# First adjacency tile in two transfers, its product with branch 0 as plain float32, and one fewer long warm-up

**Profile.** The page is one execution under the profiler, slowest core; times in us unless marked ns, Lnnn a source line. Parts: engine busy times, 40 slices in busy tenths (PEclk is TensorE's granted clock), DMA queues, the critical chain, the costliest instruction groups (busy, mean ns, idle before and its releaser), DMA issues.

```text
span 405.9 us, 5313 instructions
## 1 busy us (share of the span) xinstructions
PE 401.0 (99%) x1851; PEld 333.5 (82%) x1851; DVE 228.1 (56%) x320; ACT 198.4 (49%) x265; POOL 19.5 (5%) x27
## 2 busy tenths in 40 slices
PE   8999999999999999999999999999999999999996
PEld 5888888888888888888888888888888888888885
DVE  4887674842748335582556815568066580666432
ACT  5876476523674145740466405763066720757044
POOL 0002000010000100010000200002000020000100
PEclk9999999999999999999999999999999999999999
DMA  7999855770657508484174832648335682440100
GB/s 252 416 406 414 357 208 189 245 241 0 232 182 263 203 1 264 148 297 168 36 269 142 300 130 69 241 163 300 106 106 204 206 298 64 143 170 0 53 0 26
DMA packets 23530, 76.24 MB, mean 188 GB/s; under 512 B 2976, under 2 KB 3744, under 8 KB 23520
## 3 DMA queue, kind: packets, MB, share of 16 engines
q1 hardware_dynamic: 22032, 71.97, 50.6%
q0 software_dynamic: 1200, 3.93, 2.7%
q10 hardware_dynamic: 288, 0.20, 0.2%
HBM read 73.99 MB, written 2.10 MB: 187 GB/s over the span
## 4 chain that ended last, share of the span: by engine, by line
PE 98%; DVE 1%; ACT 0%; issue 0%; ACTq 0%
PE agg L585 26%; PE agg L583 25%; PE agg L584 25%; PE merged L669 3%; PE agg L618 3%; PE agg L628 3%; PE agg L623 3%; PE layer L660 2%; PE layer L657 2%; PE layer L656 2%; PE agg L710 1%; PE agg L600 0%; PE layer L688 0%; PE agg L604 0%; PE agg L609 0%; PE merged L677 0%
## 5 line engine op out<-in xcount | busy, mean ns | idle before, releaser
L583 PE MATMUL agg<-adj_hi,x_hi 128*128 128x512 f32 (+1 forms) x464 | 179.8, 388 | 0.0
L584 PE MATMUL agg<-adj_lo,x_hi 128*128 128x512 f32 (+1 forms) x464 | 178.8, 385 | 0.0
L585 PE MATMUL agg<-adj_hi,x_lo 128*128 128x512 f32 (+1 forms) x464 | 178.8, 385 | 0.0
L424 DVE TENSOR_TENSOR adj_lo<-adj_raw,adj_hi 128x1024 fp32r<-128x1024 f32 (+1 forms) x128 | 149.9, 1216 | 34.4 <-ACT adj_hi L275 33.1
L275 ACT ACTIVATE adj_hi<-adj_raw 128x1024 fp32r<-128x1024 f32 (+1 forms) x128 | 126.6, 1047 | 18.9 <-PE agg L585 12.2
L583 PEld LDWEIGHTS agg<-adj_hi,x_hi 128*128 128x128 f32 x464 | 87.2, 188 | 17.5 <-ACT agg L361 0.2
L584 PEld LDWEIGHTS agg<-adj_lo,x_hi 128*128 128x128 f32 x464 | 87.2, 188 | 17.5
L585 PEld LDWEIGHTS agg<-adj_hi,x_lo 128*128 128x128 f32 x464 | 87.1, 188 | 17.4
L431 DVE TENSOR_TENSOR h_lo<-agg,h_hi 128x512 fp32r<-128x512 f32 x15 | 10.4, 692 | 83.3 <-ACT h_hi L302 83.3
L302 ACT ACTIVATE h_hi<-agg 128x512 fp32r<-128x512 f32 x15 | 9.0, 599 | 94.2 <-PE agg L585 94.2
L438 DVE TENSOR_TENSOR h_lo<-h,h_hi 128x512 fp32r<-128x512 f32 x30 | 20.8, 692 | 37.4 <-ACT h L309 37.4
(11 more groups left out here) (87 smaller groups left out, 192.0 us busy)
## 6 DMA issues: line engine op xcount, KB each, us to landing
adj_raw<-adj_tiles SPq DMA_DIRECT2D x125, 512.0 KB, 4.6
x_raw<-x_units SPq DMA_DIRECT2D x15, 256.0 KB, 6.1
resid<-x POOLq DMA_DIRECT2D x8, 256.0 KB, 4.0
out<-normed POOLq DMA_DIRECT2D x7, 256.0 KB, 2.4
adj_raw<-adj_tiles SPq DMA_DIRECT2D x6, 256.0 KB, 4.6
w_raw<-w_in_out SPq DMA_DIRECT2D x1, 512.0 KB, 6.7
x_raw<-x_units ACTq DMA_DIRECT2D x1, 128.0 KB, 3.4
x_raw<-x_units SPq DMA_DIRECT2D x1, 128.0 KB, 3.1
```

Source lines behind the costliest of these rows:

```text
L424: nc.vector.tensor_tensor(adj_lo[:, u % RING, start:], adj_raw[:, u % RING, start:], adj_hi[:, u % RING, start:].bitcast(F32), ALU.subtrac ...
L583: nc.tensor.matmul(agg[s][:, at], xh, ah, start=kt == 0, stop=False, skip_group_check=goes_on)
L584: nc.tensor.matmul(agg[s][:, at], xh, al, start=False, stop=False, skip_group_check=goes_on)
L585: mm = nc.tensor.matmul(agg[s][:, at], xl, ah, start=False, stop=stop, skip_group_check=goes_on)
```

**Old kernel.**

| what | value |
|---|---|
| time, median of 3 runs | 407.8 us (407.67 to 407.96) |
| profiled execution, its own time | 407.47 us |
| its span | 405.9 us |
| TensorE (PE) busy | 401.0 us, 99% |
| VectorE (DVE) busy | 228.1 us, 56% |
| ScalarE (ACT) busy | 198.4 us, 49% |
| TensorE's share of the chain that ended last | 98% |
| HBM traffic over the span | 187 GB/s mean |

**Task.**

```python
def _cxin_conv(x, a, eps, W, b):          # a: 4096x4096, x: 4096x128, W: 3x128x128
    ax = a @ x
    h = ax + (1.0 + eps[0]) * ax
    for i in range(3):
        h = relu(h @ W[i].T + b[i])
    return h
out1 = _cxin_conv(x,  adj, eps1, W1, b1)
out2 = _cxin_conv(x2, adj, eps2, W2, b2)
y = concatenate((out1, out2), axis=1) @ Wm.T + bm
out = layernorm(x + y)                    # over the 128 features
```

**Modification.** The first adjacency tile (128x512) is loaded in two transfers, columns 0 to 255 first; the second has a semaphore of its own, for which VectorE waits before it casts the right half. TensorE waits for the raw x tile and the left half, and multiplies them as one plain float32 product into branch 0's accumulator, in place of the three float32r products of that part. The k = 0 step of `first_unit` then does branch 1 over all columns and branch 0 over the right half. The accumulator of branch 0 is started by the last long warm-up, which writes zeros to it. The warm-ups are six long ones and one short one. The fifth load of x, which overwrites the raw x tile, also waits for the float32 product.

```diff
--- before.py
+++ after.py
@@ -39,9 +39,9 @@
     XRING = 4
     SPLITS = LAYERS
     LAST = CHUNKS - 1
-    WARM_UP = 7
+    WARM_UP = 6
     BY_K = 3
-    WARM_UP_SHORT = 3
+    WARM_UP_SHORT = 1
     assert D == P and UNITS % RING == 0 and C * 4 == 2048
 
 
@@ -109,9 +109,11 @@
         adj_loaded = sems("adj_loaded", RING)
         adj_k0_loaded = sems("adj_k0_loaded", BY_K)
         adj_k0_hi = sems("adj_k0_hi", BY_K)
+        adj_first_right_loaded = sem("adj_first_right_loaded")
         adj_first_hi_right = sem("adj_first_hi_right")
         adj_first_lo = sem("adj_first_lo")
         x_first_loaded = sem("x_first_loaded")
+        raw_multiplied = sem("raw_multiplied")
         x_first_hi = sem("x_first_hi")
         x_first_lo = sem("x_first_lo")
         adj_hi_ready = sem("adj_hi_ready")
@@ -204,13 +206,16 @@
 
                 if u >= XRING:
                     sp.wait_ge(x_lo_ready, u - XRING + 1)
+                if u == XRING:
+                    sp.wait_ge(raw_multiplied, 1)
                 k = 1 if u == 0 else 0
                 sp.dma_start(x_raw[:, u % XRING, k:], x_units[u, :, k:]).then_inc(x_loaded[u % XRING], 16)
 
             def load_k0(u):
                 sp.dma_start(adj_raw[:, u, 0:C], adj_tiles[0, u, :, 0, :]).then_inc(adj_k0_loaded[u], 16)
 
-            load_k0(0)
+            sp.dma_start(adj_raw[:, 0, LEFT], adj_tiles[0, 0, :, 0, LEFT]).then_inc(adj_k0_loaded[0], 16)
+            sp.dma_start(adj_raw[:, 0, RIGHT], adj_tiles[0, 0, :, 0, RIGHT]).then_inc(adj_first_right_loaded, 16)
             for u in range(UNITS):
                 load_x(u)
                 if 0 < u < BY_K:
@@ -394,7 +399,7 @@
 
                 dve.wait_ge(x_first_loaded, 16)
                 nc.vector.tensor_copy(x_hi[:, 0], x_raw[:, 0, 0]).then_inc(x_first_hi, 1)
-                dve.wait_ge(adj_k0_loaded[0], 16)
+                dve.wait_ge(adj_first_right_loaded, 16)
                 nc.vector.tensor_copy(adj_hi[:, 0, RIGHT], adj_raw[:, 0, RIGHT]).then_inc(adj_first_hi_right, 1)
                 dve.wait_ge(x_first_hi, 1)
                 nc.vector.tensor_tensor(x_lo[:, 0], x_raw[:, 0, 0], x_hi[:, 0].bitcast(F32), ALU.subtract
@@ -585,8 +590,16 @@
                         mm = nc.tensor.matmul(agg[s][:, at], xl, ah, start=False, stop=stop, skip_group_check=goes_on)
                 return mm
 
+            def parts(k):
+
+                return [(BR1, WHOLE), (BR0, RIGHT)] if k == 0 else [(BR0, WHOLE), (BR1, WHOLE)]
+
             def first_unit():
 
+                pe.wait_ge(x_first_loaded, 16)
+                pe.wait_ge(adj_k0_loaded[0], 16)
+                nc.tensor.matmul(agg[BR0][:, LEFT], x_raw[:, 0, 0, BR0, :], adj_raw[:, 0, LEFT], start=False, stop=False
+                                 ).then_inc(raw_multiplied, 1)
                 for k in range(KU):
                     if k == 0:
                         pe.wait_ge(x_first_hi, 1)
@@ -595,18 +608,18 @@
                     else:
                         pe.wait_ge(x_hi_ready, 1)
                         pe.wait_ge(adj_hi_ready, 1)
-                    for b in range(BRANCHES):
-                        kt, xh, xl, ah, al = operands(b, 0, k, WHOLE)
-                        nc.tensor.matmul(agg[b][:, :], xh, ah, start=k == 0, stop=False)
+                    for b, at in parts(k):
+                        kt, xh, xl, ah, al = operands(b, 0, k, at)
+                        nc.tensor.matmul(agg[b][:, at], xh, ah, start=k == 0 and b == BR1, stop=False)
                     pe.wait_ge(*((x_first_lo, 1) if k == 0 else (x_lo_ready, 1)))
-                    for b in range(BRANCHES):
-                        kt, xh, xl, ah, al = operands(b, 0, k, WHOLE)
-                        nc.tensor.matmul(agg[b][:, :], xl, ah, start=False, stop=False)
+                    for b, at in parts(k):
+                        kt, xh, xl, ah, al = operands(b, 0, k, at)
+                        nc.tensor.matmul(agg[b][:, at], xl, ah, start=False, stop=False)
                 for k in range(KU):
                     pe.wait_ge(*((adj_first_lo, 1) if k == 0 else (adj_lo_ready, 1)))
-                    for b in range(BRANCHES):
-                        kt, xh, xl, ah, al = operands(b, 0, k, WHOLE)
-                        nc.tensor.matmul(agg[b][:, :], xh, al, start=False, stop=False)
+                    for b, at in parts(k):
+                        kt, xh, xl, ah, al = operands(b, 0, k, at)
+                        nc.tensor.matmul(agg[b][:, at], xh, al, start=False, stop=False)
 
             def unit_by_parts(u):
 
@@ -706,8 +719,9 @@
 
 
             pe.wait_ge(warm_ready, 1)
-            for _ in range(WARM_UP):
+            for _ in range(WARM_UP - 1):
                 nc.tensor.matmul(agg[BR1_RIGHT][:, :], warm[:, 0:P], warm[:, :], start=True, stop=True)
+            nc.tensor.matmul(agg[BR0][:, :], warm[:, 0:P], warm[:, :], start=True, stop=False)
             for _ in range(WARM_UP_SHORT):
                 nc.tensor.matmul(layer[BR0][:, 0:P], warm[:, 0:P], warm[:, 0:P], start=True, stop=True)
             first_unit()
```

**Forecast.** TensorE was taken to bound the kernel throughout; 0.8 of a product less to do at 5.33 us would gain 0.18 us, part of it perhaps lost to later DMA issues, giving 407.6 us (407.2 to 408.2).

**Effect.** Run time stayed within half a per cent, up by 0.41%.

The kernel after takes 409.14 us (median of 22 runs, 408.27 to 412.27), beside 407.93 us for the kernel before measured with it (22 runs, 407.53 to 408.72). The ratio is 1.0041, with a 95% interval of 1.003 to 1.0053: slower by 1.2 us.

A forecast was written before the change was run, and what follows sets the result against it.

The forecast's parts named there:

- may eat a part: DMA queue at the start: second transfer delays later issues by about 0.43 us, which may take part of the 0.18 us gain.
- some 0.4 us free: Unit 1's second high part: ready at 8.68 us, its product started near 9.1, so some 0.4 us free.
- TensorE's own part: Start of unit 0: short warm-up ends near 4.25 us, float32 product runs from near 4.45 to near 5.33.
- 0.88 was forecast: Float32 product in unit 0: two records, 0.22 us each, 0.44 for both, 0.88 us at half speed.
- The forecast gain of 0.18 us: Unit 0 on TensorE: 10.5 products left at 5.33 us against 11.3 before; 0.8 of a product, 0.18 us.
- The strongest way to a slower kernel: TensorE idles some 0.2 us before real work; if full speed comes 3 us later, 409.1 us; slower overall 0.08.

**Why the prediction was wrong.**

Forecast was 407.6 us (407.2 to 408.2), no difference that counts; measured were 409.14 us beside 407.93, slower by 0.41% (0.3 to 0.53%). The change split the first adjacency load in two, replaced three products by one float32 product, and cut the warm-ups.

**The main cause.** The extra transfer at the head of the DMA queue delays the next adjacency tile (k = 1 of unit 0), and TensorE waits for it. After the change that tile was issued at 2.38 in place of 1.92 us and first used at 7.72 in place of 5.16 us; TensorE stood idle for 1.96 us, and unit 1 started 1.85 us later, which is all but 0.05 us of the longer span. With the split alone, nothing changed on TensorE, the kernel took 408.92 us beside 408.07 of the kernel before. With all but the split it took 408.12 (ratio 1.0, 0.9989 to 1.0011). With the tile whole and one more transfer of 8 bytes behind it, 408.58 beside 407.99. (The 1.85 us are from one profiled execution, slower than the median; the medians lie 1.2 us apart.)

**The step that failed.** The prediction said that the second transfer pushes later issues back by about 0.43 us and that this "may eat a part", with some 0.4 us free. The issue was pushed back as said (0.46 us). The failed step is the one from issue to landing: it took the landing to move by as much as the issue. It moved by 2.56 us after the change, and by 1.30 us for an issue only 0.30 us later when a transfer of 8 bytes was added to the kernel before.

What the runs show in its place is a step by order: in the profiles of all eight kernels (before, after and six variants) the first four transfers landed 2.3 to 3.6 us after their issue and the fifth after 3.7 to 5.3. The extra transfer makes the k = 1 tile, fourth before, the fifth. The rows of the kernel before could have told as much. Its own fifth transfer, issued at 2.38 us, took 4.2 us; a k = 1 tile in its place would land near 6.6 us and let its products start near 7.4 in place of 6.79 us (an estimate from those rows, with 0.64 us for the cast and 0.16 for the hand-overs), 0.6 us later. With 8 bytes added in one row and in 128 rows they started at 7.24 and 7.46 us; after the change at 8.50.

The prediction also looked at the wrong tile. It read the slack from the second tile of unit 1. The first to run short is the k = 1 tile of unit 0: before, its high part was ready at 5.16 + 0.63 = 5.79 us and its products came at 6.79 us; with 0.14 us from the end of the cast to the product, 0.86 us was free. That would have covered 0.46 us, and doesn't cover 2.56.

**What held.** TensorE's own part went about as forecast, from an earlier start. The first real product, the float32 one, began at 4.09 us, not 4.45, since the first x tile landed early too (cast at 4.01 in place of 4.38 us). Its price was rightly sized: from its start to that of the low x products at 5.70 us are 1.61 us, in which it and one and a half high x high products ran. At 0.45 us for a full one at half speed those are 0.68 us, which leaves 0.93 us, where 0.88 was forecast. (The next record starts after 0.63 us already, but records of pipelined products overlap.) None of it reached the end: TensorE only came sooner to the wait. Even with the first tile whole, the kernel with the new products was level with the kernel before (ratio 1.0, 0.9989 to 1.0011), and in its profile TensorE waited 0.30 us for the second tile of unit 1. The forecast gain of 0.18 us is smaller than that interval, and with the tile whole the float32 product started at 4.63 us only, so whether the gain exists is open.

**The clock.** The strongest way to a slower kernel was seen in a short gap behind the warm-ups, which would make TensorE reach full speed 3 us later, with 409.1 us. No row showed such a delay. The time is near that, the cause is another: in the profiled run there was no gap (the float32 product began at 4.09 us, within the record of the last warm-up, 3.98 to 4.29 us) and the products after the wait ran at full speed (0.46 us for two, against 0.91 for four before), and the shorter warm-up with a gap of 0.33 us behind it kept the kernel at 408.12 us when the tile was left whole. The clock has a part all the same. In 7 of 22 runs after the change the mean granted clock was 0.991 to 0.996, and these took 410.6 to 412.3 us. With the split alone, 2 of 10 runs had 0.994 and were the slowest. Over all six kernels with one more transfer at the start (the change and five variants) it was 11 of 72 runs. In the 10 runs with the products changed and the tile whole none was below 0.998, nor was any in the 48 runs of the kernel before that were made beside the experiments. So the losses go with the extra transfer; that TensorE's idle time makes the clock fall is an inference from this pairing, and no profile shows such a run or where in it the clock was low. Two runs after the change, 410.0 and 411.9 us, were long at a full clock; why is not known.

**What stays open.** Why the fifth transfer takes so much longer than the fourth, and why the slip differs so much: 2.56 us for an issue 0.46 later after the change, 1.96 for 0.46 with the split alone, 1.52 for 0.46 with 8 bytes to each of 128 partitions, 1.30 for 0.30 with 8 bytes in one row, 1.43 for 0.95 with two transfers of 64 rows, 0.98 for none with the second half on ScalarE's queue. Each is from one execution, and with unchanged transfers the tile was used 0.4 us later in one profile than in another. Pieces of 1 KB aren't needed (two transfers of 64 whole rows: 409.15 us), nor bytes or rows (8 bytes in one row: 408.58 us), and the slot on the sync queue is not all of it (second half on ScalarE's queue, later slots as before: 408.6 us beside 408.07). From 4 to 6 us the DMA engines moved 218 and 150 GB/s after the change against 352 and 287 before, and with the 8 bytes in one row they were idle for a third of that time or more with transfers outstanding.

**What to carry to other kernels.**

At the start of a kernel, count the transfers ahead of each tile that TensorE will need, and find the slack of the first such tile, not of a later one. A transfer added or split there must be priced by landing, not by its slot in the queue: read in the trace before how long the transfer in the next place takes to land. Here one more transfer cost 0.6 us with 8 bytes in it and 0.9 to 1.1 us where it split a 256 KB tile. Starting TensorE earlier pays only as far as the next tile is there.

**What the runs showed of the hardware.**

- At the start of this kernel the first four transfers landed 2.3 to 3.6 us after their issue (one of 8 bytes has no recorded landing) and the fifth after 3.7 to 5.3 us, in eight profiles out of eight and with 512 KB ahead of the k = 1 tile in each.
- A transfer of 8 bytes in one row, second in the sync queue, delayed the first use of a 256 KB tile issued after it from 5.16 to 6.46 us, and the DMA engines' share fell from 1.02 and 0.93 to 0.67 and 0.57 in the two microseconds from 4 to 6 us.
- A transfer added on ScalarE's queue delayed one on the sync queue whose issue had not moved (1.92 us): first use at 6.14 in place of 5.16 us. The Trainium skill, "DMA: Bandwidth & Descriptors", section Issuing engines are not separate DMA queues, has the transfers of all issuing engines interleave on the same 16 DMA engines; this agrees.
- In kernels with one more transfer at the start, whose profiles show TensorE waiting 0.8 to 2.0 us in the first 10 us, the mean granted clock was 0.991 to 0.996 in some runs (11 of 72; 7 of 22 after the change, those with 2 us or so more in the time). In the kernels without it no run showed this (0 of 58).
